# Graph attention: the pass that turns zero scores into the mask value is made by GpSimd instead of VectorE

### What does this kernel compute?

```python
def gat_layer(x, graph, W, b):
    h = x @ W
    s = jnp.einsum('bnd,bmd->bnm', h, h) * graph
    s = jnp.where(s == 0.0, NEG_INF, s)          # NEG_INF = -1e16
    a = jax.nn.softmax(s, axis=2)
    return jnp.einsum('bnm,bmd->bnd', a, h) + b
...
heads = jax.vmap(lambda W, b: gat_layer(flow_x, graph, W, b))(Wh, bh)
...
x = jax.nn.leaky_relu(cat, negative_slope=0.01)
out = gat_layer(x, graph, W_out, b_out)
return jax.nn.leaky_relu(out, negative_slope=0.01)
```

### What does the change do?

The instruction that makes the mask tile moves from VectorE's stream to GpSimd's, operands and semaphore unchanged. GpSimd waits for the scaled scores, and from the fourth step on for the transposes that free the `probs` tile. Its sums of the head outputs are put between the mask passes at fixed steps. VectorE now issues the multiply of q + 1 and then the reduction of q, which waits for the mask of q.

```diff
@@ shifted_scores(q), VectorE
                 dve.wait_ge(scaled, q + 1)
-                if q >= 3:
-                    dve.wait_ge(turned, 2 * (q - 3) + 2)
-                nc.vector.tensor_scalar(a.probs[q % 3][:, :], a.scaled_scores[q % 2][:, :], 0.0, MASKED, ALU.is_equal, ALU.mult).then_inc(filled, 1)
                 if q + 1 < ST:
                     scaled_scores(q + 1)
                 dve.wait_ge(filled, q + 1)
@@ GpSimd
-            if not out:
-                for i in range(NI - 1):
+            mix_steps = {slots[slot_of["mix", i]][0] + 2: i for i in range(NI - 1)} if not out else {}
+            for q in range(max([ST - 1, *mix_steps]) + 1):
+                if q < ST:
+                    pool.wait_ge(scaled, q + 1)
+                    if q >= 3:
+                        pool.wait_ge(turned, 2 * (q - 3) + 2)
+                    nc.gpsimd.tensor_scalar(a.probs[q % 3][:, :], a.scaled_scores[q % 2][:, :], 0.0, MASKED, ALU.is_equal, ALU.mult).then_inc(filled, 1)
+                if q in mix_steps:
+                    i = mix_steps[q]
                     pool.wait_ge(slot_read, slot_of["mix", i] + 1)
                     if i == 0:
                         nc.gpsimd.tensor_copy(a.h2t[:, :], a.mix_part[:, :]).then_inc(mixed, 1)
```

### What did one profiled run look like?

One profiled execution on the slowest core, in us unless ns is written; L12 is line 12 of the kernel. 1 busy time (PEld: TensorE's weight loads), 2 busy tenths in 40 slices (PEclk: granted clock), 3 DMA queues, 4 the chain that ended last, 5 costly groups with the idle time before them and its releaser, 6 DMA issues. The chain is left out here.

```text
span 510.8 us, 6978 instructions; the slowest of 8 cores (500.7 to 510.8 us)
## 1 busy us (share of the span) xinstructions
PE 451.3 (88%) x2668; PEld 230.0 (45%) x2668; DVE 383.0 (75%) x518; ACT 282.7 (55%) x433; POOL 90.3 (18%) x52
## 2 busy tenths in 40 slices
PE   4799989869999999999999998977868789999981
PEld 1354555534545455554545454733643432343321
DVE  0007886599988889898898888169465798989975
ACT  1000021368776767777777676427533495978832
POOL 1000000000000000101000000100031187889940
PEclk9998899999999999999999999999988899989996
DMA  7976500400000000000000000000031000000000
GB/s 221 253 123 197 207 6 1 164 1 1 1 1 2 0 1 0 2 2 1 0 1 1 1 2 0 3 0 0 1 108 58 1 0 0 2 0 2 0 0 21
DMA packets 13616, 17.72 MB, mean 35 GB/s; under 512 B 8960, under 2 KB 10240, under 8 KB 13456
## 3 DMA queue, kind: packets, MB, share of 16 engines
q1 hardware_dynamic: 13584, 17.28, 11.8%
HBM read 17.02 MB, written 0.26 MB: 34 GB/s over the span
## 5 line engine op out<-in xcount | busy, mean ns | idle before, releaser
L647 ACT ACTIVATE l_probs<-l_probs,l_neg_max 128x1024 f32<-128x1024 f32 x72 | 82.9, 1151 | 33.4 <-DVE l_neg_max L735 33.4
L723 DVE TENSOR_TENSOR l_scaled_scores<-wide,adj_rows 128x1024 f32<-128x1024 f32 x72 | 87.9, 1220 | 10.9 <-PE wide L472 10.2
L658 ACT ACTIVATE l_probs_t<-pair 128x512 f32<-128x512 f32 x144 | 77.9, 593 | 25.9 <-PE pair L484 25.7
L484 PE MATMUL pair<-ident,l_probs 128*128 128x128 f32 x576 | 78.0, 278 | 13.1 <-ACT l_probs_t L658 8.7
L735 DVE CUSTOM_DVE_ANT_0 l_probs<-l_scaled_scores,l_probs 128x1024 f32<-128x1024 f32 x72 | 87.5, 1215 | 0.1
L484 PEld LDWEIGHTS pair<-ident,l_probs 128*128 128x128 f32 x576 | 61.6, 140 | 53.3 <-ACT l_probs L647 35.1
L472 PE MATMUL wide<-l_keys,l_xt 64*128 64x512 f32 x256 | 72.0, 640 | 0.2 <-DVE l_scaled_scores L723 0.2
L497 PE MATMUL spare<-l_probs_t,xn 128*64 128x256 f32 x480 | 65.0, 392 | 0.0
L730 DVE TENSOR_SCALAR l_probs<-l_scaled_scores 128x1024 f32<-128x1024 f32 x72 | 53.0, 736 | 8.0 <-PE pair L484 7.6
L497 PEld LDWEIGHTS spare<-l_probs_t,xn 128*64 128x64 f32 x480 | 29.1, 136 | 44.1 <-issue 30.1
L1203 DVE SCALAR_TENSOR_TENSOR adj_rows<-l_hT,l_agg_e,wide 128x1024 f32<-128x1024 f32 x32 | 40.8, 1278 | 3.5 <-PE wide L992 3.1
(11 more groups left out here) (281 smaller groups left out, 575.5 us busy)
## 6 DMA issues: line engine op xcount, KB each, us to landing
adjT<-in_adjT SPq DMA_DIRECT2D x8, 512.0 KB, 9.8
adj_rows<-in_adj SPq DMA_DIRECT2D x8, 512.0 KB, 10.6
adjT_early<-in_adjT SPq DMA_DIRECT2D x1, 2048.0 KB, 7.9
l_adjT_late<-in_adjT SPq DMA_DIRECT2D x1, 2048.0 KB, 8.4
l_w_raw<-in_weight SPq DMA_DIRECT2D x2, 768.0 KB, 19.3
l_whT<-in_WhT SPq DMA_DIRECT2D x2, 256.0 KB, 21.9
l_wh<-in_Wh SPq DMA_DIRECT2D x2, 256.0 KB, 5.6
l_maskT<-in_HT SPq DMA_DIRECT2D x2, 256.0 KB, 5.7
```

Source lines behind the costliest of these rows:

```text
L484: last = nc.tensor.transpose(k.pair[:, mc * P:(mc + 1) * P], a.probs[q % 3][:, mc * P:(mc + 1) * P], k.ident[:, :])
L647: nc.scalar.activation(a.probs[q % 3][:, :], a.probs[q % 3][:, :], ACT.Exp, bias=a.neg_max[:, col:col + 1], scale=-1.0, accum_out=a.sums[: ...
L658: nc.scalar.activation(a.probs_t[n % 2][:, h * G:(h + 1) * G, turned_columns(c)], turned_block[:, h * G:(h + 1) * G, :], ACT.Copy).then_in ...
L723: nc.vector.tensor_tensor(by_parity(a.scaled_scores[q % 2][:, :]), by_parity(k.wide[q % 2][:, :]), adj_by_parity(q % NC), ALU.mult).then_i ...
```

### What were the times without the change?

| | |
|---|---|
| median of 3 runs | 510.32 us (510.21 to 511.17) |
| the profiled execution | 512.86 us; its span 510.8 us on the slowest core (500.7 to 510.8 over the 8 cores) |
| busy in the span | TensorE 451.3 us (88%), VectorE 383.0 (75%), ScalarE 282.7 (55%), GpSimd 90.3 (18%) |
| multiply by the adjacency, L723, VectorE | x72, 87.9 us, 1220 ns each |
| reduction, L735, VectorE | x72, 87.5 us, 1215 ns each |
| mask pass, L730, VectorE | x72, 53.0 us, 736 ns each |

### Did it help?

Run time went up by 12.7%.

The kernel takes 575.01 us (median; 573.12 to 577.09) against 510.35 before: the ratio is 1.1267, with a 95% interval of 1.124 to 1.1293. The change costs about 65 us, where +3.5 was forecast. The profiled execution took 574.29 us against 512.86, and its span grew from 510.8 to 572.3 us.

A forecast was written before the change was run, and what follows sets the result against it. TensorE was taken to bound the middle heads (3.55 us a step), VectorE the last attention pass and the first head's first steps (2.88); +5 us, less 1 to 2 given back, made about +3.5: 514 us, range 505 to 528.

The forecast's parts named there:

- GpSimd's pass was put at 1.55 us: Mask pass on GpSimd: estimated at 1.55 us, twice the 824 ns of its 512-column pass less a start of 0.1.
- Two passes of GpSimd and three instructions of VectorE were to make two steps: VectorE-bound steps: two fills run back to back while a reduction waits, 2 x 1.55 + 3 x 1.14 = 6.5 us, 3.26 each.
- the shared path: One path to SBUF for VectorE and GpSimd: one waits for the other; the reduction, reading two SBUF tiles, is caught too.
- VectorE's multiply: In the steps: reads PSUM and one SBUF tile, so free of the path; its like runs at 1215 ns beside busy GpSimd.
- Little was to change in the heads: Other heads, where TensorE sets the pace: 3.26 us a step stays under 3.55, so little changes.
- the alternative: All heads: if the comparison takes 2 us or more on GpSimd, the pitch passes 3.55 and the time goes above 520 us.
- Contention: About 14 VectorE-bound steps: GpSimd and VectorE wait for each other at SBUF, 0.38 over 2.88 a step, +5 us.

### Why was the prediction wrong?

The main cause of the 65 us is the length of the pass on GpSimd. The comparison paired with a multiplication takes 3.63 us there for 128x1024 float32, measured in a quiet part of the kernel, against 0.69 on VectorE. A step had 2.88 us where VectorE set the pitch (the start of the first head and the last attention pass) and about 3.55 where TensorE did (the other heads), so GpSimd became the engine that all others wait for: VectorE stands idle for 80.5 us for the mask tile. With the pair replaced by two multiplications (1.04 us in the quiet part), which leaves out the masking, and all waits, tiles and sums left as in the change, the kernel took 507.95 us against 509.06.

Where VectorE had set the pitch, the length alone explains the loss: steps of 3.60 us in place of 2.88, which make 8.4 of the 9.9 us lost up to GpSimd's first sum, and 8 x 0.72 = 5.8 us in the last attention pass (5.3 lost behind the last sum). The other 46.3 us were lost in six heads of 35.7 us in place of 28.0 in the mean, and there the length is the condition and not the sum: eight passes of 3.60 us are 28.8 us against a head of 28.4. But they fill GpSimd, so that all else in its queue adds to the head, in one of 36.9 us the sum of the head outputs (1.2), two collisions with VectorE's reduction (1.8) and idle time (5.0).

- GpSimd's pass was put at 1.55 us. This is the step that failed: the pass took 3.63. It was doubled from a pass of 512 columns at 824 ns, but that pass multiplies and adds, and the one moved compares and multiplies. In the quiet part, two multiplications over 1024 columns took 1.04 us, one operation 2.77, and a comparison or a minimum with a multiplication 3.63. A duration was carried from one pair of operations to another as if only the size counted. The 824 ns are also a mean of two unlike passes:

```profile
393.05 1.03 POOL L1142 TENSOR_SCALAR l_beta<-l_beta_tanh 64x512 f32<-64x512 f32 x1 [10.75 <-ACT l_beta_tanh L1088]
394.59 0.62 POOL L1142 TENSOR_SCALAR l_beta<-l_beta_tanh 64x512 f32<-64x512 f32 x1 [0.51 <-POOL l_beta L1142]
```

- The Trainium skill, GPSIMD Engine Reference, section 3.1, states that a body of up to two operations per element is bound by the port at 1.03 cycles per element, and section 4.1 calls one-input work roughly line-rate. For 1024 elements at the 1.2 GHz of the same page that is an estimate of 0.88 us without the start, and the 1.04 us of the two multiplications is near it. The 2.77 us of one operation and the 3.63 of the pair that was moved are over three times that estimate, and the measurement decides.
- Two passes of GpSimd and three instructions of VectorE were to make two steps, as the reduction was to wait for a whole pass of GpSimd. This failed too. Such a formula gives (2 x 3.63 + 3 x 1.14) / 2 = 5.3 us a step for the real pass, and with it an estimate of some 130 us of loss over the 72 steps; where nothing else held them up, the steps took 3.60. The reduction is caught by the shared path, as forecast, but takes 0.8 us longer (2.05 in place of 1.22), and the next pass of GpSimd runs on beside it, so the pitch is that of the passes alone. With the change in the last attention pass alone the kernel took 515.52 us, +6.3, with eight passes of 3.60 us back to back.
- VectorE's multiply, which reads PSUM and one SBUF tile, was taken to be free of the shared path. This held: 1223 ns beside GpSimd's passes, 1220 before.
- Little was to change in the heads, since TensorE needs 3.55 us a step. The bound was read rightly, and the prediction named the alternative: a pass of 2 us or more would pass it and bring the time above 520 us. It was put down as the less likely case, and its size was not worked out. The 2 us pass 3.55 only by the formula that failed, which gives 3.7 a step for them; no run has mask passes of a length between 1.04 and 3.63 us. TensorE went from 60.00 to 50.23 us busy in a window of 60 us.
- Contention was the main term of the forecast. Beside a VectorE that keeps its mask pass, 45 passes of GpSimd into a tile that nobody reads gave 511.68 us, a ratio of 1.0057 (1.0033 to 1.0081). So contention by itself is a small loss; but in that run VectorE's reduction was not the instruction delayed (1213 ns), and in the changed kernel, where GpSimd sets the pace, two collisions are 1.8 of the 8.5 us that a head lost.
- What no step of the sum held: GpSimd works in order. Its sum of the head outputs, put between two mask passes, waits about 3.1 us in six of the seven heads (4.60 in the last), because ScalarE reads out the part to be added only after an exponential that itself needs GpSimd's last mask tile. With the sums two passes later the kernel took 558.27 us against 575.01, about a quarter of the loss. With the mask pass of 1.04 us the sums stand in the same place and wait 5.55 us, and the kernel is not slower for it, as GpSimd has that time to spare.
- Of the remaining loss in the heads, the parts (collisions, waits for TensorE's transposes, TensorE's lower clock after its waits) overlap, and no run takes them apart.

### What carries over to other kernels?

Before a pass is moved to GpSimd, its time there has to be known for that very pair of operations, from a row or a probe in a quiet stretch. Then it is compared with the step of the stage that receives it (here 3.63 against 2.88 and 3.55), not with the time that it frees on VectorE (0.60). Being just over the step is not a small loss: here 0.05 us a step over TensorE's pace came with 8.5 us a head, since an engine without time to spare adds everything else in its queue, and its collisions, to the time. An engine that works in order and gets a second task also gets the waits of both: place the occasional task behind the point where its input is surely there, and look for a loop in which that input needs the engine's own last result.

### What did the runs show of the hardware that was not expected?

- GpSimd in a quiet part of the kernel, 128x1024 float32 in SBUF, `tensor_scalar`: multiply and multiply 1.04 us; compare (== or >) or minimum and multiply 3.63; one operation, compare or multiply, 2.77. So one multiplication is slower than two. Why is open. For the comparison with a multiplication, zeros and real scores gave the same time (3.63 and 3.628 us).
- The shared path is not held to the end of GpSimd's pass. VectorE's reduction that started 0.06 us behind GpSimd's pass (249.55 and 249.49 us, changed kernel) took 2.05 us and was over by 251.6, while the pass ran to 253.1. With passes into a tile that nobody reads, a reduction that began 2.89 us into a pass (210.69 and 207.80 us) took its usual 1.21 us, though the pass ran on to 211.69. The other way round GpSimd waits for nearly all of what is left of VectorE's: a pass that started within the reduction, with about 1.0 us of it left, took 4.48 to 4.54 us for 3.63. The Trainium skill, SBUF — State Buffer, section "SBUF: two separate sides", says that whoever starts first gets the pair for the whole instruction and the other fully blocks. That fits the reduction that came first, and not the pass that came first, where the measurement decides: a 3.63 us pass held the reduction up by 0.83 us.
- After a longer idle time TensorE came back at half speed. Behind an idle time of 4.38 us (changed kernel, 283.01 us) eight transposes took 1.94 us in place of 1.09 and the four score matmuls after them 2.08 in place of 1.13, which are the two levels of its clock, 1.2 and 2.4 GHz (the granted clock from 285.0 to 287.5 us is 0.50). From 289.90 us on, after TensorE had worked with little idle time, eight transposes took 1.09 us again. Over 200 to 260 us the granted clock was 0.91, before 1.00.
